# PSUM banks for row maxima and projections between the mixture and attention units

**Trace summary.** How to read it: one execution, slowest core, us unless ns; L and a number is a source line. 1 busy time by engine, 2 the same in 40 slices (tenths; PEclk the granted TensorE clock), 3 DMA queues, 4 the chain that set the end, 5 groups by cost and what they waited for, 6 DMA issues and landing times.

```text
span 888.7 us, 10580 instructions
## 1 busy us (share of the span) xinstructions
PE 755.5 (85%) x4094; PEld 352.2 (40%) x4094; DVE 594.4 (67%) x1018; ACT 430.7 (48%) x584; POOL 4.7 (1%) x11
## 2 busy tenths in 40 slices
PE   0132988999999889999868799999978999999996
PEld 0110433444444344544454434433324444444443
DVE  7689957898975447683577676767776645554433
ACT  5989868999994222221110144554652222222222
POOL 2000000000000000000000000000000000000000
PEclk9999989999999989999977899999999999999999
DMA  9942413224430401132502640000250000000000
GB/s 244 171 102 73 140 49 93 72 85 126 109 94 1 160 31 49 49 73 52 96 2 25 124 118 3 2 1 2 80 206 1 1 13 12 13 1 13 13 13 24
DMA packets 25777, 56.35 MB, mean 63 GB/s; under 512 B 4944, under 2 KB 13104, under 8 KB 23552
## 3 DMA queue, kind: packets, MB, share of 16 engines
q1 hardware_dynamic: 25728, 55.68, 24.2%
HBM read 51.34 MB, written 4.33 MB: 63 GB/s over the span
## 4 chain that ended last, share of the span: by engine, by line
PE 72%; DVE 15%; ACT 5%; DMA 3%; issue 3%; SPq 1%; DVEq 0%; ACTq 0%
PE psum L1277 43%; PE psum L1454 7%; PE psum L1417 4%; PE psum L1536 3%; PE psum L1381 3%; DVE arena L1096 3%; DVE arena L889 3%; ACT arena L644 2%; PE psum L1521 2%; DMA arena<-in_codes_attn 2%; PE psum L1268 2%; ACT arena L630 1%; PE psum L1438 1%; PE psum L1418 1%; PE psum L1496 1%
## 5 line engine op out<-in xcount | busy, mean ns | idle before, releaser
L1277 PE MATMUL psum<-arena 128*128 128x512 f16 (+3 forms) x2096 | 416.9, 359 | 27.4 <-DVE arena L889 14.2
L1277 PEld LDWEIGHTS psum<-arena 128*128 128x128 f16 x2096 | 191.5, 99 | 249.8 <-issue 21.4
L644 ACT ACTIVATE arena<-arena 128x1024 f32<-128x1024 f32 x174 | 170.2, 1048 | 8.6 <-DVE arena L908 8.5
L1096 DVE TENSOR_REDUCE arena<-psum 128x1 f32<-128x512 f32 (+3 forms) x176 | 108.5, 639 | 47.9 <-PE psum L1418 46.2
L810 ACT ACTIVATE arena<-psum 128x1024 f32<-128x1024 f32 x80 | 80.6, 1023 | 67.0 <-PE psum L1523 34.0
L1252 DVE TENSOR_TENSOR arena<-arena 128x512 f32<-128x512 f32 x56 | 38.7, 691 | 86.3 <-ACT arena L838 86.0
L630 ACT ACTIVATE arena<-psum 128x512 f16<-128x512 f32 (+1 forms) x74 | 39.3, 559 | 117.3 <-PE psum L1381 53.4
L838 ACT ACTIVATE arena<-psum,arena 128x512 f32<-128x512 f32 x64 | 43.7, 686 | 93.1 <-PE psum L1277 90.2
L889 DVE SCALAR_TENSOR_TENSOR arena<-psum,arena 128x512 f16<-128x512 f32 (+1 forms) x74 | 45.7, 643 | 56.7 <-ACT arena L630 56.6
L1417 PE MATMUL psum<-arena 80*128 80x128 f16 (+3 forms) x256 | 73.3, 326 | 10.0 <-DVE arena L1096 7.9
L630 ACT ACTIVATE arena<-arena 128x512 f16<-128x512 f32 (+5 forms) x68 | 62.3, 952 | 31.3 <-DVE arena L1024 17.2
(11 more groups left out here) (97 smaller groups left out, 649.3 us busy)
## 6 DMA issues: line engine op xcount, KB each, us to landing
arena<-in_w_e SPq DMA_DIRECT2D x8, 1024.0 KB, 4.9
arena<-in_codes_gu SPq DMA_DIRECT2D x14, 512.0 KB, 6.8
arena<-in_codes_attn SPq DMA_DIRECT2D x8, 512.0 KB, 13.7
arena<-in_x SPq DMA_DIRECT2D x4, 1024.0 KB, 8.6
arena<-q_half SPq DMA_DIRECT2D x32, 128.0 KB, 4.4
arena<-in_scales_gu SPq DMA_DIRECT2D x14, 256.0 KB
arena<-in_codes_down SPq DMA_DIRECT2D x7, 512.0 KB, 6.9
arena<-in_scales_down SPq DMA_DIRECT2D x14, 256.0 KB
```

Of the source, the lines that this page charges most:

```text
L644: nc.scalar.activation(WB[n % 8], WB[n % 8], ACT.Prelu, bias=bias, scale=scale, alpha=slope).then_inc(S("line"), 1)
L1096: V.tensor_reduce(MX[:, tt, h:h + g], ring_max.at(key)[:, 0:g * w].rearrange("p (g w) -> p g w", g=g), AX_X, ALU.max).then_inc(ring_max.fr ...
L1277: ins = mm(dst, l, r, start=(i == 0), stop=(i == len(pairs) - 1))
```

**Starting point.**

| what | before |
|---|---|
| time, median of 3 runs (lowest to highest) | 886.19 us (885.99 to 889.74) |
| the profiled execution: its time, its span | 890.87 us, 888.7 us |
| TensorE matmul busy over the span | 755.5 us (85%) |
| VectorE busy | 594.4 us (67%) |
| ScalarE busy | 430.7 us (48%) |
| mean granted TensorE clock | 0.967 |

**Computes.**

```python
    B, S, H = hidden_states.shape
    nH, d = (NUM_HEADS, HEAD_DIM)
    scale = d ** (-0.5)
    qkv = hidden_states @ Wqkv
    q = qkv[..., :nH * d].reshape(B, S, nH, d)
    k = qkv[..., nH * d:nH * d + d]
    v = qkv[..., nH * d + d:]
    scores = jnp.einsum('bqhd,bkd->bhqk', q, k) * scale
    ...
    scores = jnp.where(causal[None, None], scores + alibi[None], NEG_INF)
    probs = jax.nn.softmax(scores, axis=-1)
    attn = jnp.einsum('bhqk,bkd->bqhd', probs, v).reshape(B, S, H)
    return attn @ Wo
```

**Change tried.** Batch 1's projections get a ring of two banks (4 and 5) in place of sharing one with batch 0's (5). The 36 maximum groups of batch 1's projections get a ring of their own with banks 2, 3, 6 and 7; the others, and all transposes of maxima, stay in banks 0 and 1. The mixture's rings are waited for ahead of these projections, and the two new rings ahead of the attention units.

```diff
@@ -305,7 +305,7 @@
         ring_s = Ring(S, "small", banks(6, 2), small_tiles)
 
         proj = [[("k", b)] + [("q", j, b) for j in range(KC)] + [("v", b)] for b in range(HF)]
-        ring_p = Ring(S, "proj", banks(5, 1), proj[0] + proj[1])
+        rings_p = [Ring(S, "proj0", banks(5, 1), proj[0]), Ring(S, "proj1", banks(4, 2), proj[1])]
         proj_split = [key for p in proj for key in p if key[0] != "v"]
         proj_at = {(6, i): [proj[0][i]] for i in range(5)}
         proj_at[7, 0] = [proj[0][5]]
@@ -341,7 +341,14 @@
             max_tiles += [(tt, "t") for tt in turn_at[place]]
             late += [(tt, done) for tt, h in max_at[place] if h + max_heads(tt) == HEADS]
         assert done == len(max_groups) and not late
-        ring_max = Ring(S, "max", banks(0, 2), max_tiles)
+        p_groups = [g for i in range(len(proj[1])) for g in max_at["p", i]]
+        ring_max = Ring(S, "max", banks(0, 2), [g for g in max_tiles if g not in p_groups])
+        ring_maxp = Ring(S, "maxp", banks(2, 2) + banks(6, 2), p_groups)
+
+        def max_ring(key):
+
+            return ring_maxp if key in p_groups else ring_max
+
         ring_sc = Ring(S, "score", banks(2, 2, 2), [(u, half) for u in range(NU) for half in range(2)])
         ring_pv = Ring(S, "pv", banks(6, 1), range(2 * TT))
         ring_pt = Ring(S, "pt", banks(7, 1), range(2 * TT))
@@ -581,7 +588,7 @@
                     mine = proj[b][:-1]
                     for n, key in enumerate(mine):
                         i = proj_split.index(key)
-                        ring_p.wait_read(sp, key)
+                        rings_p[b].wait_read(sp, key)
                         for half in range(2):
                             dst = k_dram[half][:, tokens] if key[0] == "k" else q_dram[half][P * key[1]:P * key[1] + P, tokens]
                             sp.dma_start(dst, QK_OUT[i % 2][half][0:HD if key[0] == "k" else P]).then_inc(S(f"qk_out{i % 2}"), 16)
@@ -727,6 +734,7 @@
 
             def take_projection(key):
 
+                ring_p = rings_p[key[-1]]
                 ring_p.wait_full(act, key)
                 if key[0] == "v":
                     if key[1] == 0:
@@ -1046,7 +1054,7 @@
 
             def split_projection(key):
 
-                i = proj_split.index(key)
+                i, ring_p = proj_split.index(key), rings_p[key[-1]]
                 dve.wait_ge(S("proj_high"), i + 1)
                 if key[0] == "k":
                     low(QK_OUT[i % 2][1], ring_p.at(key), HD ** -0.5 / WSCALE, QK_OUT[i % 2][0], ring_p.free(key))
@@ -1092,9 +1100,10 @@
             def row_max(tt, h):
 
                 g, key, w = max_heads(tt), (tt, h), P * (tt % 4 + 1)
-                ring_max.wait_full(dve, key)
-                V.tensor_reduce(MX[:, tt, h:h + g], ring_max.at(key)[:, 0:g * w].rearrange("p (g w) -> p g w", g=g),
-                                AX_X, ALU.max).then_inc(ring_max.free(key), 1)
+                ring = max_ring(key)
+                ring.wait_full(dve, key)
+                V.tensor_reduce(MX[:, tt, h:h + g], ring.at(key)[:, 0:g * w].rearrange("p (g w) -> p g w", g=g),
+                                AX_X, ALU.max).then_inc(ring.free(key), 1)
 
             def row_maxima(place):
                 for key in max_at.get(place, []):
@@ -1411,12 +1421,13 @@
                     ring_d.wait_all_free(pe)
                 if h == 0 and tt % 4 == 0:
                     pe.wait_ge(S(f"qx{b}"), 16 * ((2, 1)[b] + 4 + 16))
-                ring_max.wait_free(pe, key)
+                ring = max_ring(key)
+                ring.wait_free(pe, key)
                 for i in range(g):
-                    dst = ring_max.at(key)[:, w * i:w * i + w]
+                    dst = ring.at(key)[:, w * i:w * i + w]
                     mm(dst, QX[0:QROWS, h + i, P * tt:P * tt + P], KX[0:QROWS, 512 * b:512 * b + w], start=True, stop=True)
                     ins = mm(dst[:, w - P:w], IDB, MASKQ, start=False, stop=True, skip_group_check=True)
-                ins.then_inc(ring_max.full(key), 1)
+                ins.then_inc(ring.full(key), 1)
 
             def maxima(place):
                 for key in max_at.get(place, []):
@@ -1427,7 +1438,7 @@
                     key = (tt, "t")
                     g = max_heads(tt)
                     for h in (HEADS - 2 * g, HEADS - g):
-                        ring_max.wait_read(pe, (tt, h))
+                        max_ring((tt, h)).wait_read(pe, (tt, h))
                     ring_max.wait_free(pe, key)
                     nc.tensor.transpose(ring_max.at(key)[0:HEADS, 0:P], MX[:, tt, :], IDF).then_inc(ring_max.full(key), 1)
 
@@ -1546,13 +1557,15 @@
 
             for t in range(4, TT):
                 ring_s.wait_read(pe, ("TC", t))
+            rings_p[0].wait_all_free(pe)
+            ring_b.wait_all_free(pe)
+            ring_s.wait_all_free(pe)
             for i, key in enumerate(proj[1]):
                 project(key, max_at["p", i])
                 max_transposes(("p", i))
             pe.wait_ge(S("piece"), NW)
-            ring_b.wait_all_free(pe)
-            ring_p.wait_all_free(pe)
-            ring_s.wait_all_free(pe)
+            rings_p[1].wait_all_free(pe)
+            ring_maxp.wait_all_free(pe)
             for u in range(NU + 2):
                 if u < NU:
                     tt = units[u][0]
```

**Estimate beforehand.** With the new banks TensorE should set the pace in batch 1's projections: 886.2 us less 7.2 us of waits plus 1.3 us at the seam gives 880.3 us. It predicted 880.4 us, range 877.0 to 885.0 us.

**After the run.** Run time went down by 0.82%.

The kernel with the change takes 880.97 us (median of 5 runs, 880.89 to 881.99), the kernel before 886.19 us in the same rounds; the ratio on record is 0.9918, 95% interval 0.9891 to 0.9944. (The ratios on record are not the quotients of two medians, which here is 0.9941; 0.9918 stands for 7.3 us and the medians for 5.2.) The profiled execution took 880.97 us with a span of 878.8 us, 9.9 us less than the profiled span of before. Of 49 executions of the kernel before in all rounds, 8 took 884.9 to 886.6 us and the other 41 took 887.9 to 892.4 us, and the first five happened to hold three of the 8. In later rounds, beside 15 executions of before with a median of 889.68 us, the full change took 881.64 us, 8.0 us less.

What follows compares the result with a forecast made beforehand.

Steps and rivals of the forecast that it cites:

- All 7.2 us of waiting go, and TensorE then sets the pace: Batch 1's projections: TensorE's standstills of 5.2, 1.5 and 0.5 us vanish; VectorE's 3.7 us stays under TensorE's 4.1 per period.
- The two trailing maxima that VectorE takes ahead of its read are part of the wait: Projection handovers: VectorE takes two trailing maxima (1.02 us) before its read (0.68 us), and the next projection waits for that read.
- The seam costs 1.3 us, as the first score waits for all maxima: Projections to attention units: first score about 5.5 us after the value projection's start, before 4.2; costs 1.3 us.
- The waits moved ahead of the projections cost nothing: Ahead of batch 1's projections: the moved waits end on reads that were done before, so they cost nothing.
- The gain reaches the end: Attention units: they keep TensorE over 90% busy and their loads start relative to the projections, so the gain should last.
- The clock may give back 1 to 2 us, or the standstill before the first score may bring a half clock of 14 us: 500 to 520 us: denser work might save 1 to 2 us; or a 2.5 us standstill brings half clock, costing 7 us.
- 886.2 - 7.2 + 1.3 = 880.3 us: Whole kernel: time before, less TensorE's waits of 7.2 us, plus the seam's 1.3 us.

**Why the prediction was right, and where its terms were off.**

The main cause of the gain is the second PSUM bank for batch 1's projections. With one bank, TensorE stood still 1.49 us at four of the five handovers and 1.22 us (0.52 and 0.70) at the first, until ScalarE (0.60 us) and then VectorE (0.68 us, after two maxima) had read the last projection. With two banks for the projections alone, the stretch from the first projection matmul to the first score fell from 33.54 to 27.48 us and the median was 883.67 us beside 890.02 us of before. With four banks for the maxima alone, the stretch took 33.43 us and the ratio to before was 1.0005. With both, it took 25.97 us: the maxima's banks are worth 1.5 us, but only once the projections no longer hold TensorE.

- *All 7.2 us of waiting go, and TensorE then sets the pace.* Right, and too small. The forecast took 4.1 us as TensorE's own period (5.59 less the 1.49 us of idle time); it measured 3.93. The idle time in the bracket begins at the end of the last mask, 0.22 us after its start, but in unbroken work the next matmul starts 0.06 us after the mask. So each handover cost 0.17 us more than its bracket: 1.66 us, five times 8.3 us, beside 8.5 and 8.2 measured from the first projection to the value projection in two traces of the change. The same 0.17 fits two other kernels: with two projection banks alone a bracket of 0.21 us went with a period of 4.31 us, and with VectorE's read put first and one bank a bracket of 0.97 us with 5.07 us.
- *The two trailing maxima that VectorE takes ahead of its read are part of the wait.* Right, but a smaller part than it reads. With the read put ahead of them, and one bank, the standstill only fell to 0.97 us, since VectorE then waited 0.72 us for ScalarE; the stretch fell by 2.4 us and the median by 2.85 us.
- *The seam costs 1.3 us, as the first score waits for all maxima.* Right in kind; it cost 0.96 us (5.17 us from value projection to first score, 4.21 before). The term added single durations, but six reductions that ran on end took 3.40 us in all where the sum had 3.8, and two with a read 1.54 us where it had 1.7; against that it left out 0.25 us from the last reduction's end to the score. The 4.2 us that it took off were not TensorE's time at full clock either: from 506.4 us on they were run at the half clock (1.2 GHz in place of 2.4), and the same work took 2.87 us after the change. That did not move the first score, which waited for VectorE in any case; it made the standstill longer, 2.14 us. With that wait split, so that the first score waits only for the maxima in its own banks, the gap fell to 4.00 us and the time to 880.00 us.
- *The waits moved ahead of the projections cost nothing.* Right: no wait on them shows in the trace.
- *The gain reaches the end.* Right: 378.94 us from first score to end before, 378.81 us after.
- *The clock may give back 1 to 2 us, or the standstill before the first score may bring a half clock of 14 us.* Neither came about in the time. The matmuls ran at half clock from about 500.1 to 503.3 us after the change and from about 506.4 to 513.1 us before. That gave back 1.3 us of TensorE's work ahead of the first score (4.21 us to 2.87), but all of it went into the wait for VectorE, and the part behind the first score got shorter by 0.1 and 0.8 us in the two traces. A half clock did follow the 2.14 us standstill, of 3.2 us and not 14 (the one taken as the model, behind a standstill of 4.24 us, lasted in fact some 15, from 463.6 to about 479 us).
- *886.2 - 7.2 + 1.3 = 880.3 us.* The median was 880.97 us, but that closeness is partly luck: two errors of size met in it. The change is worth 7.3 to 7.6 us in the traces (5.9 forecast), and the 886.19 us that it was taken from is low for this kernel, whose later medians were 890.02 and 889.68 us; beside the second of these the full change took 881.64 us, 8.0 us less. The mechanism held; the mis-sized terms are the 7.2 us (8.5 measured) and the 1.3 us (0.96 measured).

The Trainium skill, in "PSUM — Partial Sum Buffer", section "PSUM bank collisions raise a hardware error", tells authors to guard PSUM by bank and quadrant, not by address. In this kernel both readers of a projection must be done with its bank before the next one may start there, and the first score waits for the reads of the maxima that held its banks. Every kernel here keeps such waits, so no run here shows what happens without them.

**What to carry to other kernels.**

When one bank passes from a writer through two readers in series and back, the writer's standstill is the readers' latency less the work it has in between; here a second bank took it out whole, and a better order of reads a third of it. A wider ring elsewhere was worth nothing here until the longest handover was gone: try each ring alone. Where a term of a forecast is a difference to a stretch of the kernel before, look at the clock that this stretch ran at. Banks that are lent to the next phase must be drained at the seam, so wait there only for the banks that the first instruction writes; and take several executions of the kernel before, since a median of five can sit in its rarer group.

**What the runs showed of the hardware.**

How long the half clock lasted did not go by how long TensorE had stood still just before. The table gives, for every trace, the last standstill of 0.5 us or more before the half clock near the first score (in the last row, before that score):

| kernel | standstill, and when it ended | matmuls at half clock, about |
|---|---|---|
| before | 1.49 us, 505.55 | 506.4 to 513.1 us |
| before, a second trace | 1.49 us, 506.02 | 506.9 to 513.6 us |
| before, projection read first | 0.97 us, 501.79 | 504.5 to 511.2 us |
| four maximum banks alone | 1.53 us, 509.01 | 509.0 to 515.4 us |
| two projection banks alone | 0.61 us, 501.09 | 502.9 to 509.5 us |
| full change | 2.14 us, 499.99 | 500.1 to 503.3 us |
| full change again | 2.14 us, 500.75 | 501.2 to 504.5 us |
| full, seam wait split | 0.97 us, 500.77 | none from 480 to 530 us |

From TensorE's timeline of the full change, a score for the maxima and its mask at half clock, and the same at full:

```profile
502.15 0.63 PE L1428 MATMUL psum<-arena 80*128 80x512 f16 x1
502.57 0.31 PE L1429 MATMUL psum<-arena 128*128 128x128 bf16 x1
...
503.51 0.38 PE L1428 MATMUL psum<-arena 80*128 80x512 f16 x1
503.73 0.22 PE L1429 MATMUL psum<-arena 128*128 128x128 bf16 x1
```

A matmul of 512 columns occupies 0.42 us in the first pair and 0.22 us in the second (start to start), the 1.2 and the 2.4 GHz level. The Trainium skill, in "TensorE: Matmul & The Clock Gate", section "Wait — 56ns, not 53.3ns?", gives 426.7 and 215.7 ns for 512 columns, and the trace agrees. Why the clock fell 1.8 us after a standstill of 0.61 us, and not at all after one of 0.97 us, is open. These are one or two traces of each kernel, and the mean granted clock of single executions of the kernel before went from 0.938 to 0.971, so they show no rule.
